# Chunk selection without the copy of the best gates, with the replaced row in PSUM

### Which function is being tuned?

```python
N = S // CHUNK                                  # 256 // 32 = 8 chunks
kmean = k.reshape(B, N, CHUNK, N_HEADS, HEAD_DIM).mean(axis=2)
gate = jnp.einsum('bnhd,bshd->bhsn', kmean, q)
chunk_ids = jnp.arange(N)
chunk_end = (chunk_ids + 1) * CHUNK
q_chunk = pos // CHUNK
gate = jnp.where(pos[None, None, :, None] >= chunk_end[None, None, None, :], gate, -jnp.inf)
gate = jnp.where(q_chunk[None, None, :, None] == chunk_ids[None, None, None, :], jnp.inf, gate)
_, idx = jax.lax.top_k(gate, min(TOPK, N))      # TOPK = 4
sel = jnp.any(idx[..., None] == chunk_ids, axis=-2)
allowed = sel[:, :, :, pos // CHUNK]
causal = pos[:, None] >= pos[None, :]
scores = jnp.where(allowed & causal[None, None], scores, -jnp.inf)
probs = jax.nn.softmax(scores, axis=-1)
```

### Which lines change?

The row `gate` has 16 columns for each head: 7 gates, and behind them constants written once. Before, the maximum read 8 columns, the three best gates were copied into `pick`, whose other 5 columns held MARK, and the replacement put PICKED in the place of those three gates. After, columns 8 to 12 of `gate` hold MARK and the rest a very low number; the maximum reads all 16 columns, so that its 8 results are the 5 marks and the 3 best gates, and the replacement takes them from `top` directly. The replaced row `mark` stands in columns 400 to 415 of the step's own score banks in PSUM, and no longer in SBUF.

```diff
@@ program
+MARK0 = 400
-        pick = small[:, 424:440].rearrange("p (h n) -> p h n", h=2)
-        mark = small[:, 208:240].rearrange("p (h n) -> p h n", h=2)
@@ setup on VectorE, once
-            nc.vector.memset(gate[:, :, NCAND:8], 2 * NEG)
-            nc.vector.memset(gate[:, :, 8:16], MARK)
-            nc.vector.memset(pick, MARK).then_inc(setup_by_dve, 1)
+            nc.vector.memset(gate[:, :, NCAND:16], 2 * NEG).then_inc(dve_softmax, 1)
+            dve.wait_ge(dve_softmax, 1)
+            nc.vector.memset(gate[:, :, 8:8 + 8 - (TOPK - 1)], MARK).then_inc(setup_by_dve, 1)
@@ softmax_max, once a step
-            SM_N = 5
+            SM_N, SM_0 = 4, 1
-                sm.at(v * SM_N)
+                sm.at(v * SM_N + SM_0)
                 dve.wait_ge(scores_ready, v + 1)
                 sm.count(tt(gate[:, :, 0:NCAND], cand.unsqueeze(1).to_broadcast([P, 2, NCAND]), s2[:, :, 384:384 + NCAND], ALU.subtract))
                 nc.vector.tensor_reduce(nm[q][:, 0:2], s2[:, :, 0:P], AX.X, ALU.min)
                 sm.wait(carry=True)
                 for h in range(2):
-                    i = nc.vector.max(top[:, h, :], gate[:, h, 0:8])
-                sm(i)
-
-                sm(nc.vector.tensor_copy(pick[:, :, 0:TOPK - 1], top[:, :, 0:TOPK - 1]), carry=True)
+                    i = nc.vector.max(top[:, h, :], gate[:, h, :])
+                sm(i, carry=True)
+                mark = s2[:, :, MARK0:MARK0 + 16]
                 for h in range(2):
-                    i = nc.vector.match_replace(mark[:, h, :], pick[:, h, :], gate[:, h, :], PICKED)
+                    i = nc.vector.match_replace(mark[:, h, :], top[:, h, :], gate[:, h, :], PICKED)
                 sm(i)
                 sm(nc.vector.scalar_tensor_tensor(selb[:, :, 0:NCAND], mark[:, :, 0:NCAND], PICKED, ncand.unsqueeze(1).to_broadcast([P, 2, NCAND]),
                                                   ALU.is_lt, ALU.mult), carry=True)
```

### What did one profiled run look like?

The page is one execution under the profiler, slowest core; times in us unless marked ns, Lnnn a source line. Parts: engine busy times, 40 slices in busy tenths (PEclk is TensorE's granted clock), DMA queues, the critical chain, the costliest instruction groups (busy, mean ns, idle before and its releaser), DMA issues.

```text
span 385.4 us, 7044 instructions
## 1 busy us (share of the span) xinstructions
PE 297.5 (77%) x2029; PEld 257.9 (67%) x2031; DVE 255.1 (66%) x901; ACT 226.0 (59%) x617; POOL 187.6 (49%) x192
## 2 busy tenths in 40 slices
PE   1997996799999788999978899997878134267740
PEld 0676895789888777988877798986767123045530
DVE  3677678655567787576769768685775538078890
ACT  3777978387686949768694976869566100120000
POOL 4566657465468646455864655586530013400044
PEclk9999999699999999999999999999989755678995
DMA  8991050606000000000000000000000001310011
GB/s 256 387 291 21 2 109 1 111 1 111 0 2 3 1 0 3 0 0 0 0 0 0 0 2 0 3 1 2 0 0 3 0 0 38 120 70 0 0 41 68
DMA packets 6250, 15.85 MB, mean 41 GB/s; under 512 B 784, under 2 KB 3024, under 8 KB 6224
## 3 DMA queue, kind: packets, MB, share of 16 engines
q0 software_dynamic: 2192, 7.15, 8.2%
q1 hardware_dynamic: 3184, 7.36, 5.4%
q10 hardware_dynamic: 848, 1.03, 0.8%
HBM read 17.60 MB, written 2.13 MB: 51 GB/s over the span
## 4 chain that ended last, share of the span: by engine, by line
DVE 33%; PE 31%; ACT 16%; issue 12%; POOL 4%; DMA 2%; DVEq 1%; ACTq 0%; POOLq 0%
PE banks L963 5%; ACT pp L435 5%; PE banks L1145 4%; PE banks L998 4%; ACT oT_hi L377 3%; PE banks L1009 3%; ACT pp L433 3%; DVE banks L644 3%; DVE post L551 3%; DVE small L640 3%; PE banks L969 2%; PE banks L980 2%; DVE xnrow L551 2%; DVE oT_lo L508 2%; DVE small L543 2%
## 5 line engine op out<-in xcount | busy, mean ns | idle before, releaser
L277 POOL TENSOR_TENSOR qs<-qs,tab_sb 128x512 f32<-128x512 f32 (+1 forms) x48 | 53.7, 1119 | 45.7 <-ACT qs L384 45.7
L998 PE MATMUL banks<-pp,values 128*128 128x256 f32 x128 | 40.9, 401 | 12.3 <-ACT pp L428 11.1
L280 POOL TENSOR_TENSOR qs<-qs 128x512 f32<-128x512 f32 x32 | 41.8, 1305 | 17.5 <-DVE qs L508 13.9
L383 ACT ACTIVATE qs<-banks 64x512 f32<-64x512 f32 (+1 forms) x48 | 25.1, 524 | 31.4 <-PE banks L963 25.3
L980 PE MATMUL banks<-kt,qs 128*128 128x264 f32 x128 | 42.5, 414 | 0.0
L328 POOL TENSOR_TENSOR experts<-experts,tern_h 128x512 f16<-128x512 f16 (+1 forms) x32 | 40.0, 1254 | 1.8 <-DVE tern_h L618 1.8
L1009 PE MATMUL banks<-w_hi,oT_hi 128*128 128x256 f32 x128 | 39.3, 307 | 1.9 <-DVE oT_lo L508 1.9
L433 ACT ACTIVATE pp<-banks,small 128x128 f32<-128x128 f32 x64 | 23.5, 367 | 24.7 <-DVE small L644 24.2
L1009 PE MATMUL banks<-w_lo,oT_hi 128*128 128x256 f32 x128 | 36.4, 284 | 0.0
L1009 PE MATMUL banks<-w_hi,oT_lo 128*128 128x256 f32 x128 | 36.3, 283 | 0.0
L650 DVE RECIPROCAL small<-small 128x4 f32<-128x4 f32 x32 | 5.7, 178 | 41.0 <-ACT pp L435 41.0
(11 more groups left out here) (172 smaller groups left out, 909.2 us busy)
## 6 DMA issues: line engine op xcount, KB each, us to landing
experts<-in_masks_dram POOLq DMA_DIRECT2D x8, 512.0 KB, 6.2
experts<-in_wq_dram SPq DMA_DIRECT2D x4, 512.0 KB, 12.8
experts<-in_wo_dram SPq DMA_DIRECT2D x2, 512.0 KB, 12.4
spill<-in_wo_dram SPq DMA_DIRECT2D x2, 512.0 KB, 11.9
rows<-in_x_dram SPq DMA_DIRECT2D x1, 768.0 KB, 13.4
xscore<-scratch_rows SPq DMA_DIRECT2D x2, 264.0 KB, 3.6
xscore<-scratch_rows ACTq DMA_DIRECT2D x2, 264.0 KB, 4.0
experts<-in_wk_dram SPq DMA_DIRECT2D x1, 512.0 KB, 4.5
```

Of the source, the lines that this page charges most:

```text
L277: nc.gpsimd.tensor_tensor(sw, sw, (sin_sb if width == 1 else sinq_sb)[:, :].unsqueeze(1).to_broadcast([P, width, S]), ALU.mult).then_inc(s ...
L280: nc.gpsimd.tensor_tensor(dst, dst, sw, ALU.add).then_inc(rotation_done, 1)
L998: mm(ot[:, h * S:(h + 1) * S], values[:, 0, g * D:(g + 1) * D], pT[:, h, 0:S], start=True, stop=False)
```

### How long did it take before?

| what | us |
|---|---|
| median of 3 runs (386.82 to 388.65) | 388.57 |
| the profiled execution's own time | 387.19 |
| its span | 385.4 |
| TensorE matmul busy (PE), share of the span | 297.5, 77% |
| VectorE busy (DVE) | 255.1, 66% |
| ScalarE busy (ACT) | 226.0, 59% |
| GpSimd busy (POOL) | 187.6, 49% |
| the 80 us from 130 to 210: TensorE matmul busy | 72.21 |
| the same stretch: VectorE busy | 59.99 |
| the same stretch: ScalarE busy | 59.18 |
| the same stretch: GpSimd busy | 47.68 |

### What was predicted before the run?

The attention loop was taken to pass between two near limits, VectorE's chain and TensorE: 0.69 us a step, 22 us over 32 steps, about 18 us on the path, half lost, 9 to 10 us gained: 379 us, range 370 to 385.

### What happened to the run time?

Change in run time: -3.8%.

The changed kernel takes 373.50 us (median of 4 runs, 371.82 to 374.62) against 388.54 us. The ratio is 0.962, with a 95% interval of 0.957 to 0.967: 15.0 us faster. The span of the profiled execution fell from 385.4 to 370.0 us. First the page of the changed kernel: busy time of each engine, and the chain that ended last by engine.

A forecast was written before the change was run, and what follows sets the result against it.

The forecast's parts named there:

- the bias line: L640 in each attention step, reading the marks from PSUM: from 381 ns to about 156 ns, 0.22 us less a step.
- the chain on the path in four steps of five: VectorE's selection chain sets the time in about four of five attention steps; about 18 of 22 us saved lie there.
- what the copy costs a step: Copy of the three best gates removed: 353 ns average plus roughly 0.15 us before the next instruction, 0.5 us a step.
- The forecast's sum of 22 us: VectorE's chain over 32 steps: copy 0.5 and bias line 0.22 us saved, 0.03 us charged, 0.69 us a step.
- half lost to TensorE: TensorE, busy 72.21 of 80 us, takes over soon; half of about 18 us is lost, leaving 9 to 10 us.
- The other side: Marks in PSUM cost replacement and bias line some 0.3 us more each, giving 392 us; chance of slower 0.06.

### Why was the prediction right in direction, and where its sizes were off?

The forecast was 379 us, with 370 to 385; measured were 373.5 us.

**Main cause.** In the kernel before, two small instructions of the chunk selection, with all inputs in SBUF, waited for running GpSimd instructions to end: the copy of the three best gates of two heads, and the bias line, which makes the chunks' bias out of the replaced row. The copy took 334 ns on average with a median of 171, and the bias line 380 ns with a median of 175; the 22 long instances of 64 each ended with the GpSimd instruction in which they had started. Reading an input from PSUM ends such a wait. With the replaced row in PSUM and the copy kept but reading PSUM, so with no instruction fewer, the kernel took 379.5 us: 9.1 of the 15.0 us. The other 6.0 us came when the copy itself went. With it put back in the last 24 of the 32 steps alone the gain was 2.9 us less, and with it in the first 8 alone 3.3 us less. In the profiled execution of the latter most of the loss lies where a pair of row normalisations waited longer for GpSimd (3.66 in place of 1.56 us) and TensorE, idle meanwhile, was granted half its clock. That the copy made this pair wait is not shown.

**Right in kind: VectorE's chain sets most steps, and TensorE some.** The forecast had the chain on the path in four steps of five. Of the eight steps of the second batch element all of the chain's saving came back in two, a part of it in three, and next to none in three. In the profiled executions the loop of steps became 16.0 us shorter (263.0 to 247.0), while the selection, from the start of the gate subtraction to the start of the masked minimum, became 17.0 us shorter over the 32 steps (68.50 to 51.49); 4.3 of the 16.0 us came from elsewhere, as told below.

**Right in kind, near in size: the bias line.** It was to fall from 381 to about 156 ns; it takes 172 ns, and saves 6.7 us over 32 steps where 7 were forecast. With the replaced row alone moved to PSUM the kernel took 380.3 us.

**Too large: what the copy costs a step.** The forecast charged 0.5 us, the copy's average and 0.15 us between its end and the next instruction. That gap does not go with the copy: in the changed kernel the maximum is followed by the same gap, as the timeline of one step shows.

```profile
177.81 0.24 DVE L632 MAX8 small<-small 128x8 f32<-128x16 f32 x2
178.19 0.09 DVE L636 MATCH_VALUE_LOAD banks<-small 128x8 f32 x1
178.27 0.17 DVE L636 MATCH_REPLACE8 banks<-small 128x16 f32<-128x16 f32 x1
...
178.61 0.17 DVE L638 SCALAR_TENSOR_TENSOR small<-banks,con_all 128x14 f32<-128x14 f32 x1
```

The maximum ends at 178.05 and the replacement's first instruction starts at 178.19. So the copy was worth its average of 334 ns and the 0.03 us ahead of it, 0.36 us a step. The forecast's sum of 22 us should have been about 18; the selection fell by 17.0. It was luck that this did not show in the time: it ran against the error of the next point, and with the copy at 0.36 us the forecast's own working would have given a gain of some 7 us (an estimate: 18 us, four steps in five, half of it lost).

**Wrong: half lost to TensorE.** Of some 18 us on the path the forecast counted half as lost, since TensorE was busy 72.21 of 80 us: 9 to 10 us of gain. In the second batch element the selection fell by 5.2 us and the steps by 3.3 us. Over the whole loop, without the 4.3 us of the next point, it is 11.7 us for 17.0 us: a good two thirds came back and not half. A busy share of 90% is an average. In steps 0, 1 and 7 of the second batch element (counted from 0) other engines set the time: from one gate subtraction to the next they take 10.5, 8.4 and 10.2 us after the change, and the same with the selection left out, so the chain's saving there is lost. In steps 3 and 5 VectorE set it, and all of the saving came back (1.3 us for 1.3, and 1.0 for 1.0). TensorE does take over, only later: with maximum, replacement and bias line left out the selection fell by a further 38.4 us and the time by 9.4 us.

**Missing from the sum: a wait of another instruction, and TensorE's clock.** The row normalisations are of the kind that waits too. In one place of the first batch element two of them took 3.66 us before and 1.56 us after, though nothing in them changed. TensorE idled 4.2 us there before and was granted 0.50 of its clock, where after it idled 1.6 us and kept 1.00: the 22 products that follow took 4.95 and 2.70 us. That is 4.3 us of the 16.0 us of the profiled executions. Why the pair was short is open. In both traces the first of the two waits out one GpSimd product (1.23 and 1.24 us), and the second starts 0.12 to 0.13 us into the same DMA issue of GpSimd; before it then took 2.50 us and after 0.40 us. With the copy, reading PSUM, back in the first 8 steps the pair took 3.66 us again, and with it back in the other 24 it took 1.56 us, but each kernel was profiled once. Whether every execution of the changed kernel has the short pair was not seen: the profiled one was the fastest of four (371.8 to 374.6 us), so a part of the 4.3 us may be luck. Against the 9 to 10 us of the forecast stand, by the loop, 11.7 us along the chain and 4.3 us here.

**The other side did not come.** It was that the marks (the replaced row) in PSUM would cost more than the copy did. The replacement into PSUM takes 168 ns in place of 159, and the bias line that reads them is faster.

### What carries over to other kernels?

Look at the spread of a small instruction and not at its average: a median of 171 ns under an average of 334 ns was a wait here, and the engine whose instructions ended with the long instances was the one it waited for. Where VectorE and GpSimd run side by side, try a short row between two VectorE instructions in unused columns of a PSUM bank that the step already owns: here it ended the waits of both kinds of instruction that were moved. And count what a near second limit will take from a gain step by step: where the steps differ, the binding engine in each decides, and not a busy share over all of them.

### What did the runs show of the hardware that was not expected?

- A VectorE instruction of six numbers waits out a GpSimd instruction of up to 1.3 us: 22 of 64 instances, up to 1026 ns for 175. With an input in PSUM none of the 14 bias lines of the changed kernel and none of the 19 copies (in the kernel with the copy kept but reading PSUM) that started inside a GpSimd instruction was longer than 176 ns.
- Not every GpSimd instruction holds a copy up: the 9 copies that started inside the 128x2 power of 0.7 us took 170 or 171 ns each. With the replaced row alone in PSUM one that started 0.53 us into this power took 195 ns and ended 0.03 us behind it.
- One VectorE instruction can wait through several GpSimd instructions in a row: a normalisation of 0.40 us took 2.50 us, through two DMA issues and a product. In the changed kernel the same one, started at the same place of GpSimd's work to 0.01 us, did not wait.
- A pair of normalisations that waited 2.1 us longer for GpSimd cost 4.3 us: TensorE's granted clock fell to 0.50 within an idle stretch of 4.2 us, and did not fall with one of 1.6 us at the same place. Elsewhere in the changed kernel it fell behind a shorter one: TensorE idled 1.95 us up to 264.82 us, and its granted clock was 0.51 from 266.0 to 269.5 us.
- Writing 16 numbers into PSUM in place of SBUF cost the replacement 9 ns, and reading 16 columns in place of 8 cost the maximum 9 ns.
